# Head-group mixes in pairs, contexts loaded into the space of their high parts, and value projections four slots later

**Trace summary.** One profiled execution on the slowest core, in us unless ns is written; L12 is line 12 of the kernel. 1 busy time (PEld: TensorE's weight loads), 2 busy tenths in 40 slices (PEclk: granted clock), 3 DMA queues, 4 the chain that ended last, 5 costly groups with the idle time before them and its releaser, 6 DMA issues.

```text
span 345.0 us, 7433 instructions
## 1 busy us (share of the span) xinstructions
PE 333.9 (97%) x2580; PEld 266.2 (77%) x2580; DVE 256.7 (74%) x452; ACT 250.6 (73%) x1164; POOL 50.9 (15%) x61
## 2 busy tenths in 40 slices
PE   7989899999999999999999999999999999889996
PEld 7878678888888888888887788688788888636555
DVE  2898879985998699869876784478655755647993
ACT  3456299887889688879887598687899898935300
POOL 8003011111111111111111021111111111202000
DMA  7998931396439644993496549473634344840001
GB/s 255 293 273 207 206 79 38 96 202 147 101 88 201 150 98 104 196 269 93 105 202 205 162 128 219 101 275 78 210 96 101 91 102 112 251 175 1 2 0 61
DMA packets 43287, 49.78 MB, mean 144 GB/s; under 512 B 5097, under 2 KB 24817, under 8 KB 43121
## 3 DMA queue, kind: packets, MB, share of 16 engines
q1 hardware_dynamic: 43232, 49.30, 56.3%
q10 hardware_dynamic: 16, 0.00, 0.0%
HBM read 23.60 MB, written 0.52 MB: 70 GB/s over the span
## 4 chain that ended last, share of the span: by engine, by line
PE 89%; DVE 5%; ACT 4%; issue 1%; POOL 0%; POOLq 0%
PE score L829 14%; PE att L836 9%; PE proj L758 8%; PE proj L760 8%; PE proj L759 8%; PE proj L768 8%; PE proj L770 8%; PE proj L769 8%; ACT ex L689 2%; PE score L803 2%; PE score L776 2%; PE att L776 1%; DVE q0S L1224 1%; PE proj L993 1%; PE score L1011 1%
## 5 line engine op out<-in xcount | busy, mean ns | idle before, releaser
L689 ACT ACTIVATE ex<-score,negmax 128x128 f32<-128x128 f32 x512 | 181.4, 392 | 42.6 <-DVE negmax L1384 42.0
L689 ACT ACTIVATION_READ_ACCUMULATOR ex<-score,negmax 128x1 f32 x512 | 117.8, 230 | 0.0
L1384 DVE TENSOR_REDUCE negmax<-score 128x4 f32<-128x512 f32 x128 | 86.1, 680 | 30.1 <-PE score L829 30.1
L491 POOL TENSOR_TENSOR vn<-v,rsums 128x512 f32<-128x512 f32 x31 | 33.9, 1094 | 221.6 <-DVE rsums L1392 221.6
L768 PE MATMUL proj<-wkv_hi,ctxT_hi 128*128 128x512 f32 (+1 forms) x144 | 53.5, 371 | 1.5 <-DVE v L1192 1.5
L770 PE MATMUL proj<-wkv_hi,ctxT_lo 128*128 128x512 f32 (+1 forms) x144 | 53.2, 369 | 0.0
L769 PE MATMUL proj<-wkv_lo,ctxT_hi 128*128 128x512 f32 (+1 forms) x144 | 53.1, 369 | 0.0
L760 PE MATMUL proj<-ctxT_hi,wkv_lo 128*128 128x512 f32 x120 | 47.5, 396 | 0.0
L758 PE MATMUL proj<-ctxT_hi,wkv_hi 128*128 128x512 f32 x120 | 47.5, 396 | 0.0
L759 PE MATMUL proj<-ctxT_lo,wkv_hi 128*128 128x512 f32 x120 | 47.5, 396 | 0.0
L829 PE MATMUL score<-q1S,kS 128*128 128x256 f32 x192 | 35.3, 303 | 0.0
(11 more groups left out here) (255 smaller groups left out, 423.4 us busy)
## 6 DMA issues: line engine op xcount, KB each, us to landing
kS<-k_hi SPq DMA_DIRECT2D x120, 64.0 KB, 2.1
kS<-k_hi SPq DMA_DIRECT2D x60, 128.0 KB, 2.4
kS<-k_lo SPq DMA_DIRECT2D x58, 128.0 KB, 2.3
raw<-in_ctx SPq DMA_DIRECT2D x28, 256.0 KB, 5.0
raw<-in_ctx SPq DMA_DIRECT2D x1, 1024.0 KB, 5.0
ex<-in_L_xattn_Wkv SPq DMA_DIRECT2D x2, 512.0 KB, 7.2
v<-in_L_xattn_Wq SPq DMA_DIRECT2D x1, 1024.0 KB, 10.2
ex<-in_L_xattn_Wkv SPq DMA_DIRECT2D x1, 1024.0 KB, 11.9
```

The costliest lines, as they stand in the source:

```text
L491: nc.gpsimd.tensor_tensor(vn[:, q % 2].rearrange("p t (j d) -> p t j d", j=HG), v[:, u % 2, :, m * P:(m + 1) * P].rearrange("p t (j d) -> ...
L689: ins = nc.scalar.activation(ex[:, q % 2, t, j], score[t][:, j * TQ:(j + 1) * TQ], ACT.Exp, bias=negmax[:, t, j:j + 1], accum_out=sums[:, ...
L1384: nc.vector.tensor_reduce(negmax[:, t], score[t][:].rearrange("p (j q) -> p j q", j=HG), AX.X, ALU.max, negate=True).then_inc(maxed, 1)
```

**Timings so far.**

| | before |
|---|---|
| time, median of 3 | 346.88 us (346.13 to 347.44) |
| profiled execution | 346.69 us, span 345.0 us |
| TensorE matmul busy | 333.9 us (97%), 2580 instructions |
| VectorE busy | 256.7 us (74%) |
| ScalarE busy | 250.6 us (73%) |
| GpSimd busy | 50.9 us (15%) |
| granted TensorE clock | 1.00 |
| chain that ended last | TensorE 89%, VectorE 5%, ScalarE 4% |
| ScalarE idle ahead of exponentials | 42.6 us, 42.0 of it for the maxima |
| VectorE idle ahead of maxima | 30.1 us, for scores |

**Task.**

```python
x = x + xattn(layernorm(x), ctx)       # x (2,128,512), ctx (2,2048,512)
x = x + attn(layernorm(x))
x = x + quantised(layernorm(x)) @ quantised(weight).T + bias

def xattn(input, enc):                 # 16 heads of 32
    q = heads(input @ Wq + bq)
    k, v = heads(enc @ Wkv + bkv)
    scores = einsum('bhqd,bhkd->bhqk', q, k) / sqrt(32)
    attn = softmax(scores, axis=2)     # over the 128 queries, for each key
    out = einsum('bhqk,bhkd->bhqd', attn, v)
    return merge(out) @ Wo + bo
```

**Change tried.**

- The mixes of quarters 0 to 27 are done in pairs, two behind the last slot of every even quarter; the later ones singly. There are three buffers of exponentials in place of two.
- `raw` gets two halves, which lie in the space of `ctxT_hi`'s two. A context is loaded there when TensorE has used the high parts of the unit two before, at slot 4 of a unit in place of slot 12 of the unit before. The splits into high parts wait for all four turns.
- The turns of VectorE go from slots 6, 8, 10, 12 of a unit to 10, 12, 14, 16, the high parts from behind each turn to twos behind slots 17 and 18, and the low parts to twos at slots 18 and 20.
- A unit's value pieces come four slots later, the last of them in its own first quarter; the last half values come at 118 to 121 in place of 114, 116, 118, 120.
- The eleven steps a row in which the weight is quantised are spread over slots 3 to 73, and its turns on VectorE go from 62, 64, 65, 67 to 78, 80, 82, 83.
- One product of the second batch's output projection goes from slot 126 to behind the loop; a product of the first batch's self attention goes behind the last cross product.

The diff, cut to its core:

```diff
@@ -36,6 +36,9 @@
...
 PLANES = 3
+EX = 3
+PAIRED = 28
 K_COPIES_FIRST, K_COPIES = 6, 8
...
@@ -58,14 +61,15 @@
...
         if u + 1 < UNITS:
-            plan[slot_of(u, 1, 0) if u == 0 else slot_of(u, 0, 2)] = ("V", 0, u + 1)
-            plan[slot_of(u, 1, 2)] = ("V", 1, u + 1)
+            plan[slot_of(u, 1, 2)] = ("V", 0, u + 1)
             plan[slot_of(u, 2, 0)] = ("K", 0, u + 1)
-            plan[slot_of(u, 2, 2)] = ("V", 2, u + 1)
+            plan[slot_of(u, 2, 2)] = ("V", 1, u + 1)
             plan[slot_of(u, 3, 0)] = ("K", 1, u + 1)
-            plan[slot_of(u, 3, 2)] = ("V", 3, u + 1)
-    for t, g in enumerate((114, 116, 118, 120)):
+            plan[slot_of(u, 3, 2)] = ("V", 2, u + 1)
+            plan[slot_of(u + 1, 0, 2)] = ("V", 3, u + 1)
+    for t, g in enumerate((118, 119, 120, 121)):
         plan[g] = ("Y", t, UNITS - 1)
...
@@ -73,8 +77,16 @@
...
-TURN = {slot_of(u, 0, 6 + 2 * c): (c, u + 2) for u in range(UNITS - 2) for c in range(C)}
-LOW_BEHIND = 2
+RELOAD, TURN = 4, {10: (0,), 12: (1,), 14: (2,), 16: (3,)}
+HIGH, LOW = {17: (0, 1), 18: (2, 3)}, {18: (0, 1), 20: (2, 3)}
+LAST_TURN = SLOTS * (UNITS - 2)
+def chunks_at(table, g):
+    return [(c, g2 // SLOTS + 2) for g2 in (g // SLOTS * SLOTS, g // SLOTS * SLOTS - SLOTS)
+            if 0 <= g2 < LAST_TURN for c in table.get(g - g2, ())]
 PROLOGUE = ([("T", c, 0) for c in range(C)] + [("K", m, 0) for m in range(C)]
...
@@ -86,9 +98,10 @@
 QUANT_STEPS = 11
-QUANT_SLOTS = [g for g in range(3, ALL_SLOTS) if g % 8 != 5][:QUANT_STEPS * C]
-WEIGHT_TURN = (62, 64, 65, 67)
+QUANT_IN = (0, 1, 2, 3, 4, 5, 7, 9, 15)
+QUANT_SLOTS = [g for g in range(3, 74) if g % SLOTS in QUANT_IN or g > 61][:QUANT_STEPS * C]
+WEIGHT_TURN = (78, 80, 82, 83)
 QUANT_AT = {g: divmod(n, QUANT_STEPS) for n, g in enumerate(QUANT_SLOTS)}
...
@@ -115,7 +128,7 @@
...
 ROWS_1 = (120, 124)
-CROSS_1 = (122, 126)
+CROSS_1 = (122,)
 QUERIES_MOVE, OUT_WEIGHT_LOAD = range(9, 9 + 3 * Q_COPIES, 3), 50
...
@@ -148,7 +161,9 @@
...
-        raw = sb("raw", [P, UT, E])
+        with ExitStack() as until_turned:
+            raw = until_turned.enter_context(nc.sbuf_tensor("raw", [P, 2, UT, E], F32))
         ctxT_hi = sb("ctxT_hi", [P, 2, C, UK], F32R)
...
@@ -161,7 +176,7 @@
...
         vn = sb("vn", [P, 2, UT, HG * D])
-        ex = sb("ex", [P, 2, UT, HG, TQ])
+        ex = sb("ex", [P, EX, UT, HG, TQ])
...
@@ -206,14 +221,14 @@
...
         ex_f = ex[:].rearrange("p n t j q -> p (n t j q)")
-        wkv_raw = ex_f.rearrange("p (c n) -> p c n", c=C)
+        wkv_raw = ex_f[:, 0:2 * C * E].rearrange("p (c n) -> p c n", c=C)
         wq = v[:, 1]
...
-        wo_sb = (over_q[:], raw[:])
+        wo_sb = (over_q[:], raw[:, 0])
         aWq_sb = (over_planes[:], over_wkv[:, 0])
...
@@ -307,9 +322,9 @@
         ctx_blocks = ctx_in.rearrange("b (n d j) (i r) -> n b i d j r", n=UNITS_PER_B, d=D, i=HG)
-        blocks_raw = raw[:].rearrange("p t (q r) -> p (t q) r", r=P)
-        natural_raw = raw[:].rearrange("p t (m k) -> p t k m", k=C)
-        chunk_raw = raw[:].rearrange("p t (q a k) -> p k (t q) a", k=C, a=D)
+        blocks_raw = [raw[:, par].rearrange("p t (q r) -> p (t q) r", r=P) for par in range(2)]
+        natural_raw = raw[:, 1].rearrange("p t (m k) -> p t k m", k=C)
+        chunk_raw = [raw[:, par].rearrange("p t (q a k) -> p k (t q) a", k=C, a=D) for par in range(2)]
...
@@ -355,13 +370,16 @@
...
         def _(sp):
+            def last_use(u):
+                return max(NUM["K", C - 1, u], NUM["V", UT - 1, u]) + 1
             def reload_raw(u):
...
                 else:
-                    sp.wait_ge(turned, turned_at(C - 1, u - 1))
+                    sp.wait_ge(piece, last_use(u - 2))
                 for i in range(HG):
-                    sp.dma_start(blocks_raw[head_rows(i)], ctx_blocks[u % UNITS_PER_B, u // UNITS_PER_B, i]
+                    sp.dma_start(blocks_raw[u % 2][head_rows(i)], ctx_blocks[u % UNITS_PER_B, u // UNITS_PER_B, i]
                                  ).then_inc(ctx_loaded, 16)
...
@@ -391,7 +409,7 @@
...
-            sp.dma_start(raw[:], context(0)).then_inc(first_loaded, 16)
+            sp.dma_start(raw[:, 1], context(0)).then_inc(first_loaded, 16)
             load_wkv(0, slice(0, 2 * P))
...
@@ -408,22 +426,21 @@
...
             move_queries(0, q_hi_places[4:], q_hi[:, 0])
-            reload_raw(2)
             sp.wait_ge(cols_ready, 2)
...
             for g in range(ALL_SLOTS):
+                if g % SLOTS == RELOAD:
+                    u = g // SLOTS
+                    if u + 2 < UNITS:
+                        reload_raw(u + 2)
+                    elif u + 2 == UNITS:
+                        sp.wait_ge(piece, last_use(u))
+                        sp.dma_start(wo_sb[1], weight(xWo)).then_inc(w_loaded["o", 1], 16)
                 if g in PLAN and PLAN[g][0] == "K":
                     move_keys(*PLAN[g][1:])
-                if g in TURN:
-                    c, u = TURN[g]
-                    if c == C - 1 and u + 1 < UNITS:
-                        reload_raw(u + 1)
-                    if c == C - 1 and u + 1 == UNITS:
-                        sp.wait_ge(turned, turned_at(c, u))
-                        sp.dma_start(wo_sb[1], weight(xWo)).then_inc(w_loaded["o", 1], 16)
                 if g in QUERIES_MOVE:
...
@@ -561,7 +578,7 @@
...
             def split_turned(c, u):
-                act.wait_ge(turned, turned_at(c, u))
+                act.wait_ge(turned, turned_at(C - 1, u))
                 nc.scalar.activation(ctxT_hi[:, u % 2, c], ctx_turned[:, u % 2, c], ACT.Copy).then_inc(turned_hi, 1)
...
@@ -683,10 +700,10 @@
...
                 act.wait_ge(maxed, g + 1)
-                if t == 0 and q >= 2:
-                    act.wait_ge(mixed, B + q - 1)
+                if t == 0 and q >= EX:
+                    act.wait_ge(mixed, B + q - EX + 1)
                 for j in range(HG):
-                    ins = nc.scalar.activation(ex[:, q % 2, t, j], score[t][:, j * TQ:(j + 1) * TQ], ACT.Exp,
+                    ins = nc.scalar.activation(ex[:, q % EX, t, j], score[t][:, j * TQ:(j + 1) * TQ], ACT.Exp,
                                                bias=negmax[:, t, j:j + 1], accum_out=sums[:, q % 2, t, j:j + 1])
...
@@ -694,8 +711,8 @@
...
                     split_K(*PLAN[g][1:])
-                if g in TURN:
-                    split_turned(*TURN[g])
+                for c, u in chunks_at(HIGH, g):
+                    split_turned(c, u)
                 if g == NORM_T_OUT:
...
@@ -834,12 +851,14 @@
...
                     ins = nc.tensor.matmul(att[b][D * j:D * j + D, m * TQ:(m + 1) * TQ],
-                                           vn[:, q % 2, t, j * D:(j + 1) * D], ex[:, q % 2, t, j],
+                                           vn[:, q % 2, t, j * D:(j + 1) * D], ex[:, q % EX, t, j],
                                            start=False, stop=True, skip_group_check=True)
...
                 pe.wait_ge(scaled, q + 1)
+                if q > QUARTERS - C:
+                    pe.wait_ge(done["rows_1"], q - (QUARTERS - C))
                 for t in range(UT):
...
@@ -1029,7 +1048,10 @@
...
                 if t == UT - 1 and q:
-                    mix(q - 1)
+                    if q <= PAIRED and q % 2 == 0:
+                        mix(q - 2)
+                    if q > PAIRED or q % 2 == 0:
+                        mix(q - 1)
                 if g in CROSS:
...
@@ -1062,16 +1084,16 @@
...
             pe.wait_ge(done["w_turned"], C)
-            cross(1, range(C - 2, C - 1))
+            cross(1, range(1, 2))
+            cross(1, range(2, 3))
             for t in range(UT):
...
             ins.then_inc(mixed, 1)
-            self_proj(0, range(1, 2))
             cross(1, range(C - 1, C))
-            self_proj(0, range(C // 2, C))
+            self_proj(0, range(1, C))
...
@@ -1160,9 +1182,7 @@
...
                     dve.wait_ge(ctx_loaded, 16 * HG * u)
-                    if u >= 2:
-                        dve.wait_ge(piece, max(NUM["K", C - 1, u - 2], NUM["V", UT - 1, u - 2]) + 1)
-                nc.vector.transpose(ctx_turned[:, u % 2, c].rearrange("p (j d) -> p j d", d=D), chunk_raw[:, c]
+                nc.vector.transpose(ctx_turned[:, u % 2, c].rearrange("p (j d) -> p j d", d=D), chunk_raw[u % 2][:, c]
                                     ).then_inc(turned, 1)
...
@@ -1385,13 +1405,13 @@
...
                     drain_K(index, u)
-                if g - LOW_BEHIND in TURN:
-                    turned_low(*TURN[g - LOW_BEHIND])
+                for c, u in chunks_at(LOW, g):
+                    turned_low(c, u)
                 if t == 0 and q:
...
                     nc.vector.reciprocal(rsums[:, (q - 1) % 2], sums[:, (q - 1) % 2]).then_inc(summed, 1)
-                if g in TURN:
-                    turn(*TURN[g])
+                for c, u in chunks_at(TURN, g):
+                    turn(c, u)
                 if g in WEIGHT_TURN:
...
                 if g in QUANT_AT:
```

**Estimate beforehand.** The prediction took TensorE to bound the kernel from about 51 us until a few slots before the main loop's end; 346.9 - 2.9 (pairing) + 1.3 (start) - 1.0 (end) = 344.3 us, range 342.2 to 347.0 us.

**After the run.** The edit cost 0.77% of the run time.

The changed kernel takes 349.47 us, the median of 17 runs (347.69 to 351.47), against 346.95 us before: a ratio of 1.0077, interval 1.0058 to 1.0096. It is slower by about 2.7 us, and lies above the forecast range.

What follows compares the result with a forecast made beforehand.

Steps and rivals of the forecast that it cites:

- The other edits: Context loads, VectorE turns, ScalarE splits in twos, weight turned at slots 78 to 83: lumps hidden by the scores' lead, no time counted.
- strongest rival: Splits, a 2 us mix block and turns at 78 to 83 starve ScalarE: about 349 us; slower by over 0.5%: chance 0.08.
- Pairing: Mixes 0 to 27 in 14 blocks in place of 28, each saving TensorE 0.21 us of entering and leaving: 2.9 us saved.
- The hole at the start: Slots 4 to 8 run at ScalarE's pace, as a value piece and the first mix come later: 1.3 us idle TensorE added.
- The end: Last slots of the loop: TensorE hands over to gapless ScalarE with six slots of exponentials left, not seven: about 1.0 us gained.
- The tail behind the last exponential: Behind the main loop: the tail keeps its chain, so no term in the sum.

**Why the prediction was wrong.**

The forecast was 344.3 us, faster, and the kernel takes 349.5, slower than before. **The main cause of the slowdown is a crowded transfer queue.** The change moves each context load to slot 4 of a unit, ahead of the moves of that slot's key piece; at slot 52 it then stands directly behind the 1 MB load of the output weight. VectorE, which needs those moves done before it drains the next key piece, stood still for 4.79 us at slot 57, and the maxima and low parts behind it in its list came late until slot 70, where TensorE waited 1.51 us. With the output weight's load alone put five slots earlier the kernel takes 346.38 us, 0.9994 of the time before, where the changed kernel is at 1.0077: 2.9 us. A part of that is a clock that fell in fewer of those runs; among runs in which it stood at 1.00 the difference is 2.4 us, 345.7 against 348.1. So the queue is the largest single cause, about the size of the whole slowdown. Whether it is the place in the queue or the bytes under way at once was not separated.

Point by point:

- **"The other edits move work of engines that have room, and the four-slot lead of the scores should hide their lumps."** This is the step that failed. Room of an engine was the wrong measure: VectorE is busy 73% of the span after and 74% before. It works its list in order, so one wait for a transfer stops the maxima too, and the prediction counts no queue of transfers. Its strongest rival (splits, mix blocks and turns on the same slots starve ScalarE, TensorE waits in seven units, 349 us) has this chain's end and nearly its time, but the wrong origin and place, so that its figure is luck: not the lumps at slots 78 to 83, where the changed kernel loses nothing, and not the mix blocks, but the load at slot 52. The load has two deadlines in the six slots between the high parts' last use and the first turn: loaded one slot later still, behind the key moves, the contexts came late for their turns (17.8 us of waits in four units) and the kernel took 359.24 us.
- **Pairing saves 14 x 0.21 = 2.9 us.** The mechanism was right and the term too small. With the mixes done singly again the kernel took 353.63 us, 1.0193 of before: the pairs give 4 us. The traces show 0.36 us a pair; what the term left out is that a block of 64 matmuls takes 1.88 us and not twice 1.02. The Trainium skill says, in "TensorEngine Tiling (Array Packing)", Key Properties, that changing the tiling mode drains TensorE. The traces agree that a change costs: the mixes run as 128*32, the scores as 128*128, and a group of scores takes 0.45 us ahead of a mix and 0.46 behind one in place of 0.35. That the drain is what costs was not tried alone.
- **The hole at the start costs 1.3 us of idle TensorE.** The idle time was 1.55 us in two waits, near the forecast. What was missing is that the granted clock falls behind them to half, from 2.4 to 1.2 GHz. From slot 4 to slot 12 an execution with the fall takes 16.94 us and one of the same program without it 15.39, so it costs 1.55 us more; the clock was under 1.00 in 14 of the changed kernel's 17 runs. With the two waits filled by idle matmuls the clock held in 11 of 12 runs and the kernel took 348.10 us, 1.2 us less; without filling it fell in about half of the runs of three other kernels with the same start (11 of 23). The missing value piece could not be put back for nothing: with the first unit's values in their old places the hole came at slot 18, TensorE waited 2.07 us for low parts at slot 22, the clock fell there, and the time was 349.56 us.
- **The end gains 1.0 us, as ScalarE hands over with six slots left and not seven.** The sign was wrong. The term took ScalarE for gapless from there on. Its first exponentials of slots 122 and 127 are 6.9 us apart before (296.2 to 303.1) and 8.2 us after (297.8 to 306.1), with a wait of 1.00 us for the maxima of slot 123 (300.37). Before, TensorE made the scores of slots 121 and 122 together; after, a value piece stands between them, it comes to slot 122 without that lead, and the cross product there comes ahead of the scores of slot 123. From slot 111 to 122 the kernel falls back by 2.2 us, 1.4 of it the half piece that it had still to do, and 0.88 us the wait for the last key piece's bank. In all, from slot 111 to the last exponential takes 29.7 us before and 32.1 after: with the half piece taken off, 1.0 us lost where 1.0 was to be gained. The tail behind the last exponential, which the sum kept as it was, took 0.6 us less. Spreading the pieces to 115, 116, 118 and 120 gave the lead back and changed nothing that can be told (348.38 us, 1.0065; 32.3 us for the same stretch): the bank's wait moved along and grew to 1.36 us. So the loss at the end is measured, but that the missing lead is its cause is not shown.

The sum does not close to the last tenth: the terms are of single executions, which differ by 3.8 us among themselves, and the clock falls in some of them only. What stays open is how the remaining wait at slot 70 (1.1 us with the weight's load moved) splits between the key moves and VectorE's list, which has a step of the weight's quantising in every slot from 62: no run thinned that list out alone. With the output weight moved the kernel is level with before and not 4 us faster, though the pairs give 4 us: by the terms above the start, the clock and the end take that gain.

**What to carry to other kernels.**

When a change moves a load, list what stands in the same queue ahead of and behind it, what it must land for, and which in-order engine waits on the transfers behind it: here one load of 1 MB moved seven slots away from another instead of two was worth 2.4 to 2.9 us, while VectorE and ScalarE had a quarter of their time free. Where TensorE is the bound, taking a piece of work away from a place where it cannot run ahead only makes a hole, and the hole can cost its own length again in clock; count both. And blocks of small matmuls of another shape are worth doing in twos: 0.36 us a pair here.

**What the runs showed that was not expected.**

- TensorE's clock fell from 2.4 to 1.2 GHz for 3.4 us behind waits that were short: 0.52, 0.78 and 0.77 us, with scores of some 0.6 us between them. In the kernel before the wait of 0.52 us stood there alone, and the clock stayed at 1.00. With six matmuls of 128 columns in the later two waits, whose results nobody uses, it held there, and for the whole execution in 11 of 12 runs.
- The length of the wait for the key moves at slot 57 varied between executions of programs that are the same there: 4.79 us in one, 6.55 us in another. Two runs that came to slot 57 sooner against the kernel before, by 3.0 and 3.1 us in place of 2.3, waited longer (6.55 and 6.17 us), and so did a third, 4.2 us sooner (5.45 us). So coming earlier gained little there.
- The same 32 matmuls of a mix are cheaper behind others of their kind: 0.86 us for the second block (1.88 less 1.02) in place of 1.02.
